# Weighted values of three key tiles issued back to back in a two-layer cross-attention kernel

## The chip, the core and the metric

The kernel runs on one core of a Trainium2 chip. Its engines have a queue of instructions each and meet only at semaphores: TensorE (PE, with its weight loads as PEld), VectorE (DVE), ScalarE (ACT), GpSimd (POOL) and SyncE (SP), which issues most DMAs. The metric is the device time of one launch in microseconds, as the median of repeated runs. Lower is better.

## What is computed

Eight batch elements of 100 rows (D = 256) pass through two gated layers. Each is a cross-attention to 361 context rows with 16 heads of 16 channels and then a mixture of experts. Cut to the attention of one layer:

```python
x = x + tanh(g_xattn[l]) * attention(layernorm(x), ctx)
x = x + tanh(g_ffn[l])   * experts(layernorm(x))

# attention, per batch element and head
logits  = k @ q.T * DEPTH ** -0.5 + (bias if l == 0 else mask * -1e9)   # 100 x 361
weights = softmax(logits)
attn    = weights @ v          # 100 x 16 a head
out     = attn @ wo
```

## The kernel before

**One order for all engines.** Python functions write a list of steps, and each engine walks through the same list and issues its own part of each step. `attention_order` writes the list for the eight elements of one layer (n = 0 to 7 in layer 0, 8 to 15 in layer 1). Nothing reorders it later.

**An element** has 12 units. Unit u handles four heads (group g = u // 3) and one key tile (t = u % 3, of 128, 128 and 105 keys). Its steps are:
- `ST`, scores (lines 703 and 710). TensorE writes keys x queries of four heads into bank U % 2. In layer 0 two more products add the bias (line 703). The row maxima come in through two extra rows of `qm`.
- The exponential (line 946 in layer 0, 948 in layer 1). ScalarE reads the bank and writes `pT`, one of four buffers. It waits until the weighted product of four units ago is done.
- `PV`, weighted values (line 723). Four products of 32 columns each stand side by side in the array (`tile_position=(0, 32*j)`) and accumulate over three key tiles into bank 5. The profile counts eight matmuls for these four f32 products.

**Work for later and earlier elements** lies between the units:
- `SN`, plain scores of one head of element n+1 (line 684), in one of three banks, two heads a unit in units 0 to 7 (from unit 0 to 5 for the first element of a layer, whose next has four heads done ahead). VectorE then takes the row maximum (line 1171, a fused add and maximum that writes its 100 x 361 result to `junk` and only its accumulator to `mx`). The profile shows it as a CUSTOM and a READ_ACCUMULATOR instruction, and the READ_ACCUMULATOR signals. `SN` of head x waits for the maximum of head x-3.
- `MT` in unit 8: the maxima are copied (line 1175), transposed by TensorE (line 691), negated (lines 935 and 1179) and sent by a GpSimd DMA into `qm` for the next element's `ST`.
- `CT`, `KP`, `VP` in units 1, 3 and 10: context transposes, keys and values of element n+2. VectorE makes the low parts (lines 1136, 1144 or 1146) and copies the values.
- `O1`, `O2`, `O3` in units 2, 6 and 9: the output of element n-1 (TensorE lines 732, 739 and 601; VectorE lines 1185, 1186, 1191 and 1198).
These steps share two PSUM banks in turn (`misc`): each waits in `begin` until VectorE is done with the step two before it.

Ahead of a layer's first element, the 16 `SN` of that element are issued in a row, then `MT`, then four `SN` of the next one. The first `ST` waits for the DMA behind `MT`.

Of the kernel before, what the change touches and what calls it, by code (L numbers as in the profile page):

```python
# [16 lines left out]
ALU = mybir.AluOpType  # L17
ACT = mybir.ActivationFunctionType
F32 = mybir.dt.float32
# [5 lines left out]
B, S, D = 8, 100, 256  # L25
NK = 361
KT = [128, 128, NK - 256]
# [12 lines left out]
TILES = (TOP * B * S + E * 127) // 128  # L40
SCORE_ROWS = 98
UNITS = 12

def context(n):
# [4 lines left out]
def attention_order(layer):  # L50

    n0 = layer * B
    order = [("SN", n0, h) for h in range(H)] + [("MT", n0)] + [("SN", n0 + 1, h) for h in range(4)]
    for b in range(B):
        n = n0 + b
        heads = [("SN", n + 1, h) for h in range(4 if b == 0 else 0, H)] if b + 1 < B else []
        for u in range(UNITS):
            order.append(("ST", n, u))
            order += heads[:1]
            if u >= 2:  # L60
                order.append(("PV", n, u - 2))
            order += heads[1:2]
            heads = heads[2:]
            if b >= 1:
                order += {2: [("O1", n - 1)], 6: [("O2", n - 1)], 9: [("O3", n - 1)]}.get(u, [])
            if b + 2 < B:
                transposes, keys, values = context(n + 2)
                order += {1: transposes, 3: keys, 10: values}.get(u, [])
            if u == 8 and b + 1 < B:
                order.append(("MT", n + 1))  # L70
        order += [("PV", n, UNITS - 2), ("PV", n, UNITS - 1), ("OE", n)]
    order += [("O1", n0 + B - 1), ("O2", n0 + B - 1), ("O3", n0 + B - 1)]
    return order

# [62 lines left out]
def gated_layers(nc, x, ctx, fside, mask, g_xattn, g_ffn, w0, f0, w1, f1, out):  # L137

    prep = [("PB", 0), ("PM", 0), ("PC", 0)]
    order = (norm_order(0) + [("AW", 0, c) for c in range(4)] + query_order(0) + sum(context(0), [])  # L140
             + [("PR", 0)] + prep + sum(context(1), []) + attention_order(0)
             + norm_order(1) + ffn0_order()
             + norm_order(2) + query_order(1) + sum(context(B + 1), []) + attention_order(1)
             + norm_order(3) + ffn1_order())

# [8 lines left out]
    def sb(name, shape, dt=F32, stack=None):  # L154
        return (stack or st).enter_context(nc.sbuf_tensor(name, shape, dt))

    def sem(name):
        return st.enter_context(nc.semaphore(name))

    bank = [st.enter_context(nc.psum_tensor(f"bank{i}", [128, 512], F32)) for i in range(8)]  # L160
# [62 lines left out]
    a1 = ExitStack()  # L223
# [1 line left out]
    qs = sb("qs", [96, H // 2, HALF], F32R, a1)  # L225

    qm = [sb(f"qm{i}", [SCORE_ROWS, H, S], F32R, a1) for i in range(3)]
    junk = sb("junk", [S, 2, NK], F32, a1)
    pT = sb("pT", [128, 4, 4 * S], F32, a1)
    pv = sb("pv", [128, 4, S], F32, a1)  # L230
    rden = sb("rden", [S, H], F32, a1)
    an = sb("an", [S, D], F32, a1)
# [68 lines left out]
    sn_ready, max_done, max_twice = sem("sn_ready"), sem("max_done"), sem("max_twice")  # L301
# [285 lines left out]
    def _(pe):  # L587
# [126 lines left out]
        def weighted_values(s):  # L714
            _, n, u = s
            g, t = u // 3, u % 3
            U = UNITS * n + u
            done(("VP", n, 2))
            pe.wait_ge(exp_done, U + 1)
            if u == 0 and n >= 1:  # L720
                pe.wait_ge(pv_out, n)
            for j in range(4):
                ins = pe.matmul(bank[5][32 * j:32 * j + 32, g * S:(g + 1) * S], vA[n % 3][0:KT[t], t, 4 * g + j, :],  # L723
                                pT[0:KT[t], U % 4, j * S:(j + 1) * S], start=(t == 0), stop=(t == 2),
                                tile_position=(0, 32 * j), skip_group_check=True)
            ins.then_inc(pv_done, 1)

# [141 lines left out]
    def _(act):  # L869
# [67 lines left out]
        def exps(s):  # L937
            _, n, u = s
            t = u % 3
            U = UNITS * n + u  # L940
            if U >= 4:
                act.wait_ge(pv_done, U - 3)
            dst = pT[0:KT[t], U % 4]
            act.wait_ge(st_ready, U + 1)
            if n < B:
                act.activation(dst, bank[U % 2][0:KT[t], 0:HALF], ACT.Exp).then_inc(exp_done, 1)  # L946
            else:
                act.activation(dst, bank[U % 2][0:KT[t], 0:HALF], ACT.Exp,  # L948
                               bias=maskT[0:KT[t], t, n - B:n - B + 1]).then_inc(exp_done, 1)
# [78 lines left out]
    def _(dve):  # L1028
# [133 lines left out]
        def maxima(s):  # L1162
            _, n, h = s
            x_ = H * n + h
            dve.wait_ge(sn_ready, x_ + 1)
            if n >= B and h == 0:
                dve.wait_ge(mrow_ready, n - B + 1)
            if x_ >= 2:
                dve.wait_ge(max_done, x_ - 1)
            add = fnat[:] if n < B else mrow[:, n % 2]  # L1170
            dve.tensor_tensor_reduce(junk[:, x_ % 2], bank[2 + x_ % 3][0:S, 0:NK], add, 1.0, -3.0e38, ALU.add, ALU.max,  # L1171
                                     mx[:, n % 2, h:h + 1]).then_inc(max_done, 1)
            if h == H - 1:
                dve.wait_ge(max_done, x_ + 1)
                dve.tensor_copy(mx[:, n % 2, 32:48], mx[:, n % 2, 0:16]).then_inc(max_twice, 1)
# [273 lines left out]
```

## Time and profile before

| | |
|---|---|
| median of 3 runs | 858.56 us (855.35 to 862.0) |
| profiled execution, span | 854.1 us |
| PE busy | 690.2 us (81%), 4890 instructions |
| DVE busy | 550.8 us (64%), 1354 instructions |
| ACT busy | 372.6 us (44%) |
| POOL busy | 237.4 us (28%) |
| chain that ended last, by engine | PE 42%, issue 24%, DVE 18%, ACT 7% |

Times in a timeline are in us from the span's start. A row gives start, duration, engine, line, operation, output and inputs, and how many instructions it merges. In brackets stands how long the engine was idle before it and which instruction released it. Matmuls overlap and their ends are modelled, so for TensorE the distance from start to start is read, not the duration. Layer 0's attention lies at about 61 to 239 us, layer 1's at about 356 to 510 us, and the experts behind each.

### The profile page before, as it was taken

The numbers are of one execution on the slowest core, as the hardware profiler recorded it, in microseconds if no ns is written. First come the engines' busy times: TensorE is split into PE (matmuls) and PEld (weight loads), VectorE is DVE, ScalarE is ACT, GpSimd is POOL, SyncE is SP. The second block draws the span as 40 slices with busy tenths as digits, with TensorE's granted clock in tenths as the row PEclk, the third lists the DMA queues.
The fourth block names the chain that finished last, engine by engine and source line by source line (L and its number), as shares of the span: only waits on it lengthen the run. The fifth ranks groups of instructions, "written<-read, shape, count | busy, mean of one in ns | idle before, by whom it ended". The sixth has DMA issues, their size and how long they took to land.

```text
span 854.1 us, 14917 instructions
## 1 busy us (share of the span) xinstructions
PE 690.2 (81%) x4890; PEld 521.3 (61%) x4890; DVE 550.8 (64%) x1354; ACT 372.6 (44%) x628; POOL 237.4 (28%) x168
## 2 busy tenths in 40 slices
PE   1658999999947995688999974359999999999940
PEld 0646888887726884457777642236767767776730
DVE  5467566666168776456677736626877887787723
ACT  1312444443425332144555552235667566656500
POOL 8011111110000000323322100643454355345424
PEclk9967999999957996779999985567999999999985
DMA  5532352222030020644632200667254215320013
GB/s 143 133 88 51 79 129 70 69 71 47 2 112 1 18 53 0 172 131 102 147 78 62 55 1 4 208 227 232 67 153 148 64 33 167 121 67 21 14 34 94
DMA packets 57662, 74.08 MB, mean 87 GB/s; under 512 B 9032, under 2 KB 51892, under 8 KB 57588
## 3 DMA queue, kind: packets, MB, share of 16 engines
q1 hardware_dynamic: 54516, 69.63, 29.1%
q0 software_dynamic: 3072, 3.49, 1.4%
q8 instruction: 42, 0.69, 0.3%
q14 instruction: 32, 0.26, 0.1%
HBM read 80.09 MB, written 7.83 MB: 103 GB/s over the span
## 4 chain that ended last, share of the span: by engine, by line
PE 42%; issue 24%; DVE 18%; ACT 7%; POOL 4%; DMA 3%; SPq 1%; ACTq 0%; DVEq 0%; POOLq 0%
PE bank L601 20%; DVE e_lo L1330 9%; PE bank L684 5%; ACT e_hi L993 4%; PE bank L723 4%; PE bank L703 4%; PE bank L710 4%; POOL x_slots L571 2%; POOL yk L580 2%; PE bank L845 2%; DVE junk L1171 2%; PE bank L654 1%; DVE h1f L1378 1%; DMA xres<-in_x_dram 1%; PE bank L732 1%
## 5 line engine op out<-in xcount | busy, mean ns | idle before, releaser
L564 POOL TENSOR_TENSOR e_lo<-e_raw,e_hi 128x1024 fp32r<-128x1024 f32 x40 | 112.6, 2832 | 138.8 <-ACT e_hi L993 138.8
L1330 DVE TENSOR_TENSOR e_lo<-e_raw,e_hi 128x1024 fp32r<-128x1024 f32 x80 | 138.0, 1742 | 16.3 <-ACT e_hi L993 16.3
L993 ACT ACTIVATE e_hi<-e_raw 128x1024 fp32r<-128x1024 f32 x120 | 122.4, 1050 | 52.4 <-PE bank L601 35.1
L684 PE MATMUL bank<-ks,qm 96*100 96x362 f32 x256 | 93.0, 392 | 8.5 <-issue 3.6
L525 POOL TENSOR_TENSOR qm<-qs,hmask 96x1600 fp32r<-96x1600 f32 x16 | 45.6, 2851 | 134.8 <-DMA qs<-q_lo 115.0
L946 ACT ACTIVATE pT<-bank 128x400 f32<-128x400 f32 (+1 forms) x96 | 48.4, 504 | 77.2 <-PE bank L710 76.6
L710 PE MATMUL bank<-qm,ks 98*128 98x200 f32 (+1 forms) x384 | 74.7, 277 | 4.6 <-DMA qm<-nm 4.1
L1171 DVE CUSTOM_DVE_ANT_0 junk<-bank,fnat 100x361 f32<-100x361 f32 x128 | 64.2, 532 | 21.7 <-PE bank L684 18.9
L601 PE MATMUL bank<-e_hi,xst_hi 128*128 128x512 f32 x160 | 72.1, 450 | 2.8 <-DVE e_lo L1330 2.3
L723 PE MATMUL bank<-pT,v 128*32 128x100 f32 (+1 forms) x1536 | 69.6, 260 | 4.8 <-ACT pT L948 2.7
L948 ACT ACTIVATE pT<-bank,maskT 128x400 f32<-128x400 f32 (+1 forms) x96 | 56.5, 593 | 38.0 <-PE bank L710 36.2
L541 POOL DMA_DIRECT2D qm<-nm x32 | 16.8, 527 | 201.8 <-DVE nm L1179 201.8
L1171 DVE CUSTOM_DVE_ANT_0 junk<-bank,mrow 100x361 f32<-100x361 f32 x128 | 60.7, 530 | 18.7 <-PE bank L684 13.8
L601 PE MATMUL bank<-e_hi,h_hi 128*128 128x256 f32 (+1 forms) x224 | 66.3, 296 | 7.8 <-DVE h_lo L1311 6.2
L710 PEld LDWEIGHTS bank<-qm,ks 98*128 98x128 f32 (+1 forms) x384 | 65.9, 186 | 9.3 <-issue 7.2
L601 PE MATMUL bank<-e_hi,xst_lo 128*128 128x512 f32 x160 | 64.8, 405 | 0.0
L601 PE MATMUL bank<-e_lo,xst_hi 128*128 128x512 f32 x160 | 64.5, 403 | 0.0
L601 PE MATMUL bank<-e_hi,h_lo 128*128 128x256 f32 (+1 forms) x224 | 63.2, 282 | 0.0
L601 PE MATMUL bank<-e_lo,h_hi 128*128 128x256 f32 (+1 forms) x224 | 63.1, 282 | 0.0
L684 PEld LDWEIGHTS bank<-ks,qm 96*100 96x100 f32 x256 | 43.6, 177 | 30.2 <-issue 15.3
L601 PEld LDWEIGHTS bank<-e_hi,h_hi 128*128 128x128 f32 (+1 forms) x224 | 40.9, 183 | 15.0 <-issue 6.4
L723 PEld LDWEIGHTS bank<-pT,v 128*32 128x32 f32 (+1 forms) x1536 | 30.9, 108 | 30.9 <-issue 16.9
(245 smaller groups left out, 1468.9 us busy)
## 6 DMA issues: line engine op xcount, KB each, us to landing
e_raw<-in_L_ffn_W_dram SPq DMA_DIRECT2D x120, 512.0 KB
ks<-k_hi SPq DMA_DIRECT2D x128, 90.5 KB, 2.2
ks<-k_lo SPq DMA_DIRECT2D x64, 90.5 KB, 2.2
cnat<-in_ctx_dram SPq DMA_DIRECT2D x16, 256.0 KB, 2.8
qs<-q_hi SPq DMA_DIRECT2D x32, 100.0 KB, 2.2
x_slots<-w_raw SPq DMA_DIRECT2D x1, 2560.0 KB, 9.6
xs<-x_slots SPq DMA_DIRECT2D x20, 128.0 KB, 2.4
y_slots<-yo SPq DMA_DIRECT2D x20, 128.0 KB, 2.1
```

The source lines that it names most:

```text
L525: pool.tensor_tensor(qm[n % 3][0:96].rearrange("p (g h) q -> p g h q", h=2), qs[:, :, b % 4 * S:b % 4 * S + S].bitcast(F32).unsqueeze(2).t ...
L564: pool.tensor_tensor(e1[j % 2][1][:, c], e1_raw[:, c], e1[j % 2][0][:, c].bitcast(F32), ALU.subtract)\
L601: ins = pe.matmul(dst, a, b, start=first and i == 0 and j == 0, stop=last and i == len(pairs) - 1 and j == 2)
L684: pe.matmul(bank[2 + x_ % 3][0:S, 0:NK + 1], qm[n % 3][0:96, h, :], ks[n % 3][0:96, h // 2, :], start=True, stop=True).then_inc(sn_ready, 1)
L703: pe.matmul(bank[U % 2][0:KT[t], 0:HALF], part[:, 128 * t:128 * t + KT[t]], ident4[:], start=(i == 0), stop=False)
L710: ins = pe.matmul(bank[U % 2][0:KT[t], c:c + 2 * S], ks[n % 3][:, g2, 128 * t:128 * t + KT[t]], qm[n % 3][:, 2 * g2:2 * g2 + 2, :], start= ...
L723: ins = pe.matmul(bank[5][32 * j:32 * j + 32, g * S:(g + 1) * S], vA[n % 3][0:KT[t], t, 4 * g + j, :], pT[0:KT[t], U % 4, j * S:(j + 1) * ...
L946: act.activation(dst, bank[U % 2][0:KT[t], 0:HALF], ACT.Exp).then_inc(exp_done, 1)
L948: act.activation(dst, bank[U % 2][0:KT[t], 0:HALF], ACT.Exp, bias=maskT[0:KT[t], t, n - B:n - B + 1]).then_inc(exp_done, 1)
L993: act.activation(e1[j % 2][0][:, c], e1_raw[:, c], ACT.Copy).then_inc(r_high, 1)
L1171: dve.tensor_tensor_reduce(junk[:, x_ % 2], bank[2 + x_ % 3][0:S, 0:NK], add, 1.0, -3.0e38, ALU.add, ALU.max, mx[:, n % 2, h:h + 1]).then_ ...
L1330: dve.tensor_tensor(e1[j % 2][1][:, c], e1_raw[:, c], e1[j % 2][0][:, c].bitcast(F32), ALU.subtract)\
```

## The change

Three things change, all in the attention of both layers.
- `attention_order` no longer issues `PV` one unit at a time, two units behind its `ST`. It issues three in a row: units 0 to 2 in unit 4, units 3 to 5 in unit 7, units 6 to 8 in unit 10, and units 9 to 11 at the end as before. In units 4 and 7 the three stand between the unit's two `SN`.
- `pT` has five buffers in place of four. The exponential of unit U waits for the weighted product of unit U-5.
- `junk` has one row buffer in place of two. The maximum of head x now waits for that of head x-1, where it waited for that of x-2.

```diff
+P_BUFS = 5
@@ attention_order
             order.append(("ST", n, u))
             order += heads[:1]
-            if u >= 2:
-                order.append(("PV", n, u - 2))
+            if u >= 4 and u % 3 == 1:
+                order += [("PV", n, u - 4 + i) for i in range(3)]
             order += heads[1:2]
...
-        order += [("PV", n, UNITS - 2), ("PV", n, UNITS - 1), ("OE", n)]
+        order += [("PV", n, UNITS - 3 + i) for i in range(3)] + [("OE", n)]
@@ gated_layers
-    junk = sb("junk", [S, 2, NK], F32, a1)
-    pT = sb("pT", [128, 4, 4 * S], F32, a1)
+    junk = sb("junk", [S, NK], F32, a1)
+    pT = sb("pT", [128, P_BUFS, 4 * S], F32, a1)
@@ weighted_values
-                                pT[0:KT[t], U % 4, j * S:(j + 1) * S], start=(t == 0), stop=(t == 2),
+                                pT[0:KT[t], U % P_BUFS, j * S:(j + 1) * S], start=(t == 0), stop=(t == 2),
@@ exps
-            if U >= 4:
-                act.wait_ge(pv_done, U - 3)
-            dst = pT[0:KT[t], U % 4]
+            if U >= P_BUFS:
+                act.wait_ge(pv_done, U - P_BUFS + 1)
+            dst = pT[0:KT[t], U % P_BUFS]
@@ maxima
-            if x_ >= 2:
-                dve.wait_ge(max_done, x_ - 1)
+            if x_ >= 1:
+                dve.wait_ge(max_done, x_)
             add = fnat[:] if n < B else mrow[:, n % 2]
-            dve.tensor_tensor_reduce(junk[:, x_ % 2], bank[2 + x_ % 3][0:S, 0:NK], add, 1.0, -3.0e38, ALU.add, ALU.max,
+            dve.tensor_tensor_reduce(junk[:], bank[2 + x_ % 3][0:S, 0:NK], add, 1.0, -3.0e38, ALU.add, ALU.max,
                                      mx[:, n % 2, h:h + 1]).then_inc(max_done, 1)
```

The line numbers of the changed kernel are higher by one (723 becomes 724, 1171 becomes 1172). Only TensorE's order changes; the other engines issue the same instructions in the same order.

On TensorE, in units 4 and 5 of an element of layer 0, before:

```order
L703 MATMUL bank<-ident,f_hi 128x400
L703 MATMUL bank<-ident,f_lo 128x400
L710 MATMUL bank<-qm,ks 128x200 x2
L684 MATMUL bank<-ks,qm 100x362
L723 MATMUL bank<-pT,v 32x100 x4
L684 MATMUL bank<-ks,qm 100x362
L703 MATMUL bank<-ident,f_hi 105x400
L703 MATMUL bank<-ident,f_lo 105x400
L710 MATMUL bank<-qm,ks 105x200 x2
L684 MATMUL bank<-ks,qm 100x362
L723 MATMUL bank<-pT,v 32x100 x4
L684 MATMUL bank<-ks,qm 100x362
```

The same two units after the change, still on TensorE:

```order
L704 MATMUL bank<-ident,f_hi 128x400
L704 MATMUL bank<-ident,f_lo 128x400
L711 MATMUL bank<-qm,ks 128x200 x2
L685 MATMUL bank<-ks,qm 100x362
L724 MATMUL bank<-pT,v 32x100 x12
L685 MATMUL bank<-ks,qm 100x362
L704 MATMUL bank<-ident,f_hi 105x400
L704 MATMUL bank<-ident,f_lo 105x400
L711 MATMUL bank<-qm,ks 105x200 x2
L685 MATMUL bank<-ks,qm 100x362 x2
```

Unit 4 now carries the weighted values of three units in one run of twelve products, and unit 5 has none: its two `SN` follow each other.

On TensorE, from the end of unit 7 to `MT` in unit 8 (the product with `mx`), before:

```order
L684 MATMUL bank<-ks,qm 100x362
L723 MATMUL bank<-pT,v 32x100 x4
L684 MATMUL bank<-ks,qm 100x362
L703 MATMUL bank<-ident,f_hi 105x400
L703 MATMUL bank<-ident,f_lo 105x400
L710 MATMUL bank<-qm,ks 105x200 x2
L723 MATMUL bank<-pT,v 32x100 x4
L691 MATMUL bank<-ident,mx 48x100
```

The same place after the change:

```order
L685 MATMUL bank<-ks,qm 100x362
L724 MATMUL bank<-pT,v 32x100 x12
L685 MATMUL bank<-ks,qm 100x362
L704 MATMUL bank<-ident,f_hi 105x400
L704 MATMUL bank<-ident,f_lo 105x400
L711 MATMUL bank<-qm,ks 105x200 x2
L692 MATMUL bank<-ident,mx 48x100
```

Between the last `SN` and `MT` only the scores of unit 8 are left; the weighted values that stood there have moved behind it, into unit 10.

## Rows read from the trace of the kernel before

**Rows 1.** Stretches: one element of layer 0, one of layer 1.
```profile
core 0: us, PE busy (x) PEld busy (x) DVE busy (x) ACT busy (x) POOL busy (x), PEclk, DMA share, GB/s
137.60:159.24 21.64, 21.30 (x214) 17.81 (x210) 13.73 (x47) 8.91 (x19) 4.26 (x4) 1.00 0.29 71
425.74:444.29 18.55, 17.51 (x190) 13.57 (x186) 13.55 (x48) 9.79 (x19) 5.19 (x5) 1.00 0.37 89
```

**Rows 2.** Timeline, TensorE, layer 0: unit 1, which has no weighted values.
```profile
138.62 0.34 PE L703 MATMUL bank<-ident,f_hi 100*128 100x400 f32 x1
...
139.51 0.79 PE L654 MATMUL bank<-ident,cnat 128*128 128x128 f32 x6
```

**Rows 3.** Timeline, TensorE, layer 0: unit 6, with weighted values between two heads.
```profile
126.44 0.34 PE L703 MATMUL bank<-ident,f_hi 100*128 100x400 f32 x1
...
127.27 0.38 PE L723 MATMUL bank<-pT,v 128*32 128x100 f32 x8
127.58 0.41 PE L684 MATMUL bank<-ks,qm 96*100 96x362 f32 x1
127.83 0.34 PE L739 MATMUL bank<-ident,an 100*128 100x100 f32 x2
```

**Rows 4.** Timeline, TensorE: end of an element, units 9, 10 and 11.
```profile
136.47 0.55 PE L723 MATMUL bank<-pT,v 128*32 128x100 f32 x16
137.29 0.38 PE L723 MATMUL bank<-pT,v 105*32 105x100 f32 x8 [0.26 <-ACT pT L946]
137.60 0.46 PE L703 MATMUL bank<-ident,f_hi 100*128 100x400 f32 x1
```

**Rows 5.** Timeline, layer 1: the last two maxima of element 10, and MT.
```profile
436.68 0.53 DVE L1171 CUSTOM_DVE_ANT_0 junk<-bank,mrow 100x361 f32<-100x361 f32 x1
437.13 0.09 DVE L1171 DVE_READ_ACCUMULATOR2_ANT mx<- 100x1 f32 x1
437.13 0.53 DVE L1171 CUSTOM_DVE_ANT_0 junk<-bank,mrow 100x361 f32<-100x361 f32 x1
437.59 0.09 DVE L1171 DVE_READ_ACCUMULATOR2_ANT mx<- 100x1 f32 x1
437.71 0.18 DVE L1175 COPY mx<-mx 100x16 f32<-100x16 f32 x1
438.03 0.25 PE L691 MATMUL bank<-ident,mx 100*48 100x100 f32 x1 [0.53 <-DVE mx L1175]
```

**Rows 6.** Timeline, VectorE, layer 1: where the unbroken chain of maxima begins.
```profile
433.69 0.53 DVE L1171 CUSTOM_DVE_ANT_0 junk<-bank,mrow 100x361 f32<-100x361 f32 x1
...
436.40 0.36 DVE L1191 TENSOR_TENSOR a_lo<-bank,a_hi 128x200 fp32r<-128x200 f32 x1
```

**Rows 7.** Timeline, TensorE, layer 0: last SN of an element, and MT.
```profile
150.84 0.41 PE L684 MATMUL bank<-ks,qm 96*100 96x362 f32 x1
...
152.18 0.25 PE L691 MATMUL bank<-ident,mx 100*48 100x100 f32 x1
```

**Rows 8.** Timeline, layer 0: context low parts on VectorE, and O1 on TensorE.
```profile
140.53 0.97 DVE L1136 TENSOR_TENSOR c_lo<-bank,c_hi 128x361 fp32r<-128x361 f32 x2
...
141.50 0.60 PE L732 MATMUL bank<-ident,pv 128*100 128x128 f32 x4
```

**Rows 9.** Instructions writing `junk`, in the lead-in of layer 0 and of 1.
```profile
L1171 DVE CUSTOM_DVE_ANT_0 junk<-bank,fnat x16: 526/530/531, 61.7 to 68.5; 100x361 f32<-100x361 f32 x16
...
L1171 DVE CUSTOM_DVE_ANT_0 junk<-bank,mrow x16: 528/529/535, 357.7 to 364.5; 100x361 f32<-100x361 f32 x16
```

**Rows 10.** Timeline, TensorE: first scores of layer 0 behind its lead-in.
```profile
73.46 0.72 PE L710 MATMUL bank<-qm,ks 98*128 98x200 f32 x2 [1.29 <-DMA qm<-nm]
```

**Rows 11.** Timeline, last elements: a unit of layer 0, exponentials of layer 1.
```profile
223.30 0.45 PE L703 MATMUL bank<-ident,f_hi 100*128 100x400 f32 x1
...
224.38 0.43 PE L703 MATMUL bank<-ident,f_hi 100*105 100x400 f32 x1
...
497.48 2.69 ACT L948 ACTIVATE pT<-bank,maskT 128x400 f32<-128x400 f32 x4 [0.50 <-PE bank L710]
```

## The prediction

> **What bounds the kernel now.** The change touches only attention, so I first read the stretches, one full element of each layer. In layer 0 TensorE is busy for 21.30 of 21.64 us and VectorE for 13.73. In layer 1 it is 17.51 of 18.55 and 13.55 [rows 1]. Layer 0 is bound by TensorE. In layer 1 TensorE is short of work by 1 us an element, so something else is last for part of it. The timeline says what: in units 0 to 7 VectorE takes 16 maxima besides its other work. In layer 1, where scores need no bias products, its maxima run without a gap from 433.69 on [rows 6], and MT waits 0.53 us for their copy [rows 5]. So a unit on TensorE is worth its full price in layer 0, little in units 0 to 8 of layer 1, and a slower maximum costs most in layer 1.
>
> **Part 1, the grouping.** I price a unit's weighted values by two start-to-start distances in layer 0. A unit with scores and two heads takes 139.51 - 138.62 = 0.89 us without them [rows 2], and 127.83 - 126.44 = 1.39 us with them [rows 3]. A single PV so costs 0.50 us, of which 0.31 pass from its start to the next start [rows 3]; the rest is a late start and a slow matmul behind it. Sixteen matmuls in a row last 0.55 us against 0.38 for eight [rows 3, 4], so a further unit in a run adds 0.17. Its bound from above is the 0.31 to the next start. Below 0.17 I see no reason to go, since that row is already a run. I take 0.17, because the new runs are of the same form as that row. Three singles cost 1.50 and a run of three 0.50 + 0.34 = 0.84, so a run saves 0.66. An element has three new runs (its fourth is there already). That is 2.0 us if TensorE is last everywhere, and 16 elements would give 32 us.
>
> Not all of it arrives, even with the maxima as fast as now. (a) MT. From the last SN to MT pass 152.18 - 150.84 = 1.34 us [rows 7]. It is the latency of maximum, copy and signal, and PV of unit 6 stood inside it. That PV moves behind MT, and the wait stays. So the third run saves 0.50 + 0.50 - 0.84, about 0.15, not 0.66. (b) O1 needs the bank that VectorE frees with the first low part. That part, half of the row of 0.97, ends at 141.02, and O1 starts at 141.50 [rows 8]. Without PV in unit 2 TensorE is there 0.50 earlier, at 141.00; it also needs about 0.1 for the signal, so some 0.1 us is lost.
>
> **Part 2, five buffers.** The exponential of unit 4 has the fifth buffer and does not wait. That of unit 5 needs PV 0, which TensorE issues in unit 4, before the scores that this exponential reads. The later ones stand alike, so this part costs nothing. With four buffers the exponential of unit 4 would stand behind PV 0, one head later than now. ScalarE has that time in layer 0 (8.91 us busy of 21.64 [rows 1]).
>
> **Part 3, one `junk` row.** No row of before has a maximum that waits for the one just ahead of it. The nearest below: maxima in a row start 437.13 - 436.68 = 0.45 us apart, the next one beginning with the READ_ACCUMULATOR of the last [rows 5]. The nearest to the new case is the copy behind the last maximum, which does wait for it on the same engine: it starts 437.71 - 437.13 = 0.58 after that maximum's start [rows 5], 0.03 to 0.04 after the READ_ACCUMULATOR's end. A wait seen from another engine is the far bound: the copy ends at 437.89 and MT starts at 438.03 [rows 5], 0.14 later, which gives 0.68. I take 0.58, so plus 0.125 us for every maximum that finds its data ready. The low end is plus 0, the high one plus 0.23.
>
> Here a page speaks otherwise. The Trainium skill, "VectorE: DVE Perf Modes", section "The DRAIN you can't avoid", says that the pipeline is emptied after each instruction anyway and that a semaphore after each one costs nothing extra. Rows 5 show instructions that overlap by 0.08 us where nothing holds them. By that rule the sum would be that of rival A below.
>
> What the slower maxima do, place by place. Behind each in VectorE's queue stand low parts, reciprocal, the copy of the maxima and `nm`; TensorE waits for them in SN (three banks), O1, the second KP and MT.
> - Lead-in, once a layer. Sixteen maxima start at 61.7 to 68.5 and 357.7 to 364.5, 0.453 apart [rows 9], and MT, its DMA and the first scores hang on them in series [rows 10]. Fifteen steps of 0.125 are +1.9 us, twice.
> - Layer 0, elements 1 to 6. The four maxima ahead of the low parts end 3 x 0.125 = 0.38 later, and so does O1: with (b) it loses 0.4 to 0.5. Two runs give 1.32, less 0.45, and the last maxima start up to 0.1 later than their SN allow, as VectorE is then just behind TensorE: MT comes 0.8 earlier. The third run adds 0.15. That is -0.9 each, -5.4 in all.
> - Layer 1, elements 9 to 14. From 433.69 to MT there are eight maxima and one low part without a gap [rows 5, 6]. Their start hangs on the keys, which TensorE reaches no earlier: two PV less (1.0 us) are eaten by SN and O1 waiting for the maxima ahead. Seven steps of 0.125 make MT 0.87 us late, the third run returns 0.15: +0.7 each, +4.2 in all. The next element's scores come 6 us behind MT (444.29 against 438.03 [rows 1, 5]), so its DMA stays hidden.
> - First elements (0 and 8): heads end in unit 5, and MT waits for nothing. Layer 0 takes three runs, 1.98, less 0.4 for waits at SN: -1.6. In layer 1 exponentials of 2.69 / 4 = 0.67 us pace the units without heads [rows 11], so I take half of the runs' worth, -0.9.
> - Last elements (7 and 15): no heads. A unit takes 1.08 us in layer 0 [rows 11]. Between runs three scores in a row use two banks, and the third waits about 0.3 for an exponential: -0.37 a run, -1.1. In layer 1 the exponentials leave -0.2 a run, -0.6.
>
> **Sum.** Layer 0: 1.9 - 5.4 - 1.6 - 1.1 = -6.2. Layer 1: 1.9 + 4.2 - 0.9 - 0.6 = +4.6. Together -1.6 us. Against the profiled span of 854.1 that gives 852.5. The median of the runs shown is 4.5 above that span, and the change is taken off it: 858.56 - 1.6, about 857 us. The grouping and the single row about cancel, layer 0 gaining what lead-ins and layer 1 lose.
>
> **The rivals.**
> - **A, the wait costs nothing** (plus 0 in part 3), the rule above. For it speaks that the next maximum needs no result of the last; against it the copy's 0.58. Then layer 0 gets 6 x -1.3, -1.65 and -1.1, so -10.6. In layer 1 the keys come about 0.35 earlier for want of two PV, and the maxima with them: 6 x -0.5, -1.0 and -0.6, so -4.6. Sum -15.2: 843 us, faster.
> - **B, the wait costs 0.23** (signal as dear as between engines). Against the forecast each step in an unbroken chain costs 0.1 more: lead-ins 2 x 1.5, layer 1 6 x 0.7, layer 0, where VectorE then is last from the keys on, 6 x 0.6. Sum +10.8: 868 us, slower. It decides once the gap behind READ_ACCUMULATOR is over 0.13 us where I take 0.04. Against it speak rows 5 alone.
> - **C, the grouping does not do what it says**: a further unit in a run costs 0.31. Each run saves 0.28 less. Layer 0 loses 6 x 0.84, 0.84 and about 0.4, layer 1 only 6 x 0.28 (the third run; waits for VectorE hide the others) and 0.4. Sum +8.4: 865 us. For it speaks that matmul ends are modelled, so 0.17 is no start-to-start distance.
>
> **How the numbers follow.** About 1% is what a measurement of this kernel can tell from no change, so under 850 is faster and over 867 is slower. The forecast has 0.62, its own range being 852 to 862 (a quarter of the gains or losses of one layer either way, and the spread of medians). A has 0.15, B 0.10, C 0.13. The range 846 to 866 takes in the forecast, C and the upper edge of A, and leaves out most of A and B, about 0.2. Faster is A and a little of the forecast's edge, 0.17. Slower is B, less its part below 867, and some of C, 0.10. The rest, 0.73, is within 1%.
>
> **What would show the steps right or wrong.** Maxima in a row start 0.57 to 0.58 apart, and each lead-in is about 1.9 us longer. Matmuls of line 724 stand in runs of 24, about 0.72 long, the next start some 0.65 behind the first. An element of layer 0 takes about 20.7 in place of 21.64 us, one of layer 1 about 19.3 in place of 18.55. MT waits longer for the copy, by 0.5 us or so in layer 0. If layer 1 is not longer, part 3 is wrong; if layer 0 is shorter by 1.3 or more, its waits are.

## The result, and the profile after

The changed kernel takes 886.17 us, the median of 4 runs (881.76 to 888.5), against 858.65 us (855.35 to 862.0) for the kernel before. The ratio is 1.032, with a 95% interval of 1.0275 to 1.0365. The prediction of 857 us, within 846 to 866, was wrong: the change makes the kernel 3.2% slower. The profiled executions have spans of 886.8 and 854.1 us, 32.7 apart. Single executions of a kernel can be over 1.5% longer than its fastest one; medians and ratios leave those out (two of the four of fill_pe, one of ten each of bufs_only and swap_waits_mt), but the profiles of fill_pe and swap_waits_mt are of such executions.

The page of the kernel after, first the busy times, then the granted clock in 40 slices and the chain that ended last, by engine and by line:

```profile
span 886.8 us, 14917 instructions
PE 702.9 (79%) x4890; PEld 541.2 (61%) x4890; DVE 560.7 (63%) x1354; ACT 372.3 (42%) x628; POOL 237.1 (27%) x168
...
PEclk9966999999858987589898965555999999999985
...
PE 48%; DVE 27%; issue 9%; ACT 8%; POOL 4%; DMA 3%; SPq 1%; DVEq 0%; ACTq 0%; POOLq 0%
```

VectorE's share of the chain has gone from 18% to 27%, and the same 4890 TensorE instructions are busy for 702.9 us instead of 690.2. So there are two things to look for: a wait for VectorE, and a reason for the same matmuls to last longer.

Stretches of the kernel after: the first lead-in, layer 0 from its first copy of the maxima to its last evacuation of weighted values, the same of layer 1, and the rest (the experts of layer 1). Then one element of each layer, and 6 us of the element of layer 1:

```profile
core 0: us, PE busy (x) PEld busy (x) DVE busy (x) ACT busy (x) POOL busy (x), PEclk, DMA share, GB/s
61.30:72.16 10.86, 7.36 (x14) 2.81 (x13) 8.66 (x33) 0.00 (x0) 0.00 (x0) 0.65 0.39 90
72.16:233.85 161.69, 149.09 (x1572) 131.66 (x1572) 95.11 (x324) 66.54 (x142) 25.51 (x22) 0.97 0.27 65
368.23:531.39 163.16, 140.91 (x1380) 113.64 (x1380) 99.15 (x331) 74.94 (x143) 32.64 (x28) 0.84 0.28 66
531.39:886.80 355.41, 277.97 (x1314) 193.96 (x1314) 233.97 (x326) 174.64 (x236) 147.27 (x72) 0.84 0.31 99
117.83:139.35 21.52, 19.88 (x214) 17.78 (x210) 13.90 (x47) 8.87 (x19) 4.39 (x4) 1.00 0.44 106
412.68:435.37 22.69, 19.65 (x189) 16.13 (x186) 14.63 (x48) 9.79 (x19) 6.04 (x5) 0.85 0.50 116
426.96:433.10 6.14, 6.14 (x47) 5.67 (x47) 2.45 (x6) 1.44 (x3) 2.19 (x3) 0.50 0.44 100
```

The same four stages of the kernel before:

```profile
61.65:69.03 7.38, 5.70 (x14) 2.28 (x13) 7.35 (x33) 0.00 (x0) 0.00 (x0) 0.86 0.54 124
69.03:233.60 164.57, 160.10 (x1572) 131.67 (x1572) 93.77 (x324) 66.97 (x143) 25.51 (x22) 0.97 0.26 64
365.06:505.07 140.01, 128.09 (x1380) 97.56 (x1380) 92.53 (x331) 75.26 (x144) 32.98 (x28) 0.97 0.34 83
505.07:854.10 349.03, 270.94 (x1314) 190.25 (x1314) 233.98 (x326) 174.22 (x236) 147.29 (x72) 0.86 0.32 101
```

Set against the terms of the sum:

| stage | before | after | difference | predicted |
|---|---|---|---|---|
| two lead-ins | 7.38, 7.39 | 10.86, 10.86 | +7.0 | +3.8 |
| layer 0, elements | 164.57 | 161.69 | -2.9 | -8.1 |
| layer 1, elements | 140.01 | 163.16 | +23.2 | +2.7 |
| experts of layer 1 | 349.03 | 355.41 | +6.3 | 0 |
| start and experts of layer 0 | | | -0.9 | 0 |
| sum | | | +32.7 | -1.6 |

(The stretches are cut at rounded times, so a last digit can differ by one.) Most of the miss is in layer 1. Its granted clock is 0.84 there, where it was 0.97. With one more us of VectorE's time an element (14.63 against 13.55 in [rows 1]) the element takes 22.69 us, not 18.55.

Instructions that write `junk` in the first lead-in, of the kernel after ([rows 9] of before):

```profile
L1172 DVE CUSTOM_DVE_ANT_0 junk<-bank,fnat x16: 525/535/536, 61.3 to 71.6; 100x361 f32<-100x361 f32 x16
```

Fifteen steps take 10.3 us, 0.685 each by the unrounded starts, against 0.453 before and a forecast of 0.58. The timeline of layer 1 shows the same spacing in element 10, at the last two maxima for element 11, then `MT` and what follows it on TensorE ([rows 5] of before are the same place one element later: the last two maxima for element 12, taken in element 11, and not those of element 10):

```profile
425.25 0.52 DVE L1172 CUSTOM_DVE_ANT_0 junk<-bank,mrow 100x361 f32<-100x361 f32 x1
425.70 0.08 DVE L1172 DVE_READ_ACCUMULATOR2_ANT mx<- 100x1 f32 x1
425.93 0.54 DVE L1172 CUSTOM_DVE_ANT_0 junk<-bank,mrow 100x361 f32<-100x361 f32 x1
426.39 0.08 DVE L1172 DVE_READ_ACCUMULATOR2_ANT mx<- 100x1 f32 x1
426.51 0.18 DVE L1176 COPY mx<-mx 100x16 f32<-100x16 f32 x1
426.83 0.33 PE L692 MATMUL bank<-ident,mx 100*48 100x100 f32 x1 [1.51 <-DVE mx L1176]
426.96 0.72 PE L711 MATMUL bank<-qm,ks 98*128 98x200 f32 x2
...
429.27 1.23 PE L724 MATMUL bank<-pT,v 128*32 128x100 f32 x24
430.43 0.58 PE L602 MATMUL bank<-w_hi,c_hi 128*128 128x256 f32 x1
```

Three things are to be seen. The next maximum starts 0.15 after the end of the READ_ACCUMULATOR (425.78 to 425.93), while the copy, which also waits for a maximum just ahead of it, starts 0.04 after one (426.47 to 426.51). `MT` waits 1.51 us where it waited 0.53. And behind `MT` TensorE runs at half its clock, 1.2 GHz in place of 2.4: the last of the stretches above has a clock of 0.50, and the run of 24 takes 1.23 us where it takes 0.72 in layer 0.

TensorE in layer 0, after: `O1`, a run of 24 with the head behind it, and `MT` ([rows 3, 7, 8] of before):

```profile
121.98 0.64 PE L733 MATMUL bank<-ident,pv 128*100 128x128 f32 x4 [0.54 <-DVE c_lo L1137]
...
126.22 0.72 PE L724 MATMUL bank<-pT,v 128*32 128x100 f32 x24
126.88 0.41 PE L685 MATMUL bank<-ks,qm 96*100 96x362 f32 x1
...
132.41 0.25 PE L692 MATMUL bank<-ident,mx 100*48 100x100 f32 x1 [0.83 <-DVE mx L1176]
```

The grouping behaves as forecast: 24 matmuls last 0.72 us, and the head behind them starts 0.66 after them. But `O1` waits for VectorE for 0.54 and `MT` for 0.83, and the element takes 21.52 us for a forecast of 20.7.

### The profile page after: what moved, and what is told of

It reads as the page before. It is cut to its first block, busy times and chain, and to the rows that moved or that the text cites. A ratio compares the mean times of both kernels' runs of the same rounds, so it can differ in the third digit from the quotient of the medians.

```text
span 886.8 us, 14917 instructions
## 1 busy us (share of the span) xinstructions
PE 702.9 (79%) x4890; PEld 541.2 (61%) x4890; DVE 560.7 (63%) x1354; ACT 372.3 (42%) x628; POOL 237.1 (27%) x168
## 4 chain that ended last, share of the span: by engine, by line
PE 48%; DVE 27%; issue 9%; ACT 8%; POOL 4%; DMA 3%; SPq 1%; DVEq 0%; ACTq 0%; POOLq 0%
PE bank L602 27%; DVE e_lo L1331 9%; DVE junk L1172 8%; ACT e_hi L994 4%; PE bank L711 4%; PE bank L704 4%; PE bank L724 3%; PE bank L685 3%; POOL x_slots L572 2%; PE bank L846 2%; POOL yk L581 2%; PE bank L637 1%; DVE h1f L1379 1%; PE bank L733 1%; PE bank L655 1%
## 5 line engine op out<-in xcount | busy, mean ns | idle before, releaser
L1172 DVE CUSTOM_DVE_ANT_0 junk<-bank,mrow 100x361 f32<-100x361 f32 x128 | 68.3, 533 | 30.1 <-PE bank L685 16.0
L1172 DVE CUSTOM_DVE_ANT_0 junk<-bank,fnat 100x361 f32<-100x361 f32 x128 | 68.3, 533 | 29.8 <-PE bank L685 17.8
L711 PE MATMUL bank<-qm,ks 98*128 98x200 f32 (+1 forms) x384 | 78.7, 292 | 3.0 <-DMA qm<-nm 2.7
L602 PE MATMUL bank<-e_hi,xst_hi 128*128 128x512 f32 x160 | 74.5, 465 | 2.2 <-DVE e_lo L1331 1.6
L711 PEld LDWEIGHTS bank<-qm,ks 98*128 98x128 f32 (+1 forms) x384 | 70.2, 201 | 8.2 <-issue 5.6
L602 PE MATMUL bank<-e_hi,xst_lo 128*128 128x512 f32 x160 | 66.8, 418 | 0.0
L602 PE MATMUL bank<-e_lo,xst_hi 128*128 128x512 f32 x160 | 66.6, 417 | 0.0
L724 PE MATMUL bank<-pT,v 128*32 128x100 f32 (+1 forms) x1536 | 54.2, 271 | 4.6 <-ACT pT L949 2.5
L1012 ACT ACTIVATE h1f<-bank 128x512 f32<-128x512 f32 x40 | 23.7, 592 | 60.0 <-PE bank L837 60.0
```

What stands on the lines that cost most here:

```text
L602: ins = pe.matmul(dst, a, b, start=first and i == 0 and j == 0, stop=last and i == len(pairs) - 1 and j == 2)
L711: ins = pe.matmul(bank[U % 2][0:KT[t], c:c + 2 * S], ks[n % 3][:, g2, 128 * t:128 * t + KT[t]], qm[n % 3][:, 2 * g2:2 * g2 + 2, :], start= ...
L1172: dve.tensor_tensor_reduce(junk[:], bank[2 + x_ % 3][0:S, 0:NK], add, 1.0, -3.0e38, ALU.add, ALU.max, mx[:, n % 2, h:h + 1]).then_inc(max_ ...
```

## The experiments

One theory for the miss was that a maximum behind another costs 0.23 us more, and that TensorE's clock, which falls behind the longer waits, adds to it. Against it stood that the single row itself is slow (a write behind a write of the same place), or that the grouping is dearer than it looked. Ten kernels were run, each beside runs of the kernel before on its chip:

| run | what it is | median us | ratio to before | interval |
|---|---|---|---|---|
| one_row | single row alone | 899.12 | 1.048 | 1.042 to 1.053 |
| pure_wait | after, two rows, same wait | 886.12 | 1.028 | 1.020 to 1.035 |
| group_2rows | after, two rows, old wait | 850.39 | 0.988 | 0.984 to 0.993 |
| bufs_only | five buffers alone | 857.73 | 0.998 | 0.994 to 1.002 |
| swap_waits | after, two waits swapped | 861.6 | 1.002 | 1.000 to 1.005 |
| one_row_swap | one_row, waits swapped | 877.25 | 1.020 | 1.016 to 1.024 |
| fill_pe | after, TensorE filled | 872.33 | 1.015 | 1.008 to 1.022 |
| group_2rows_fill | group_2rows, filled | 848.03 | 0.989 | 0.984 to 0.995 |
| group_2rows_mt | group_2rows, two units ahead of `MT` | 843.82 | 0.982 | 0.979 to 0.984 |
| swap_waits_mt | swap_waits, the same | 852.06 | 0.991 | 0.987 to 0.995 |

### The two parts of the change alone

**one_row** takes back the grouping and the fifth buffer and keeps the single row with its wait:

```diff
-            if u >= 4 and u % 3 == 1:
-                order += [("PV", n, u - 4 + i) for i in range(3)]
+            if u >= 2:
+                order.append(("PV", n, u - 2))
...
-        order += [("PV", n, UNITS - 3 + i) for i in range(3)] + [("OE", n)]
+        order += [("PV", n, UNITS - 2), ("PV", n, UNITS - 1), ("OE", n)]
...
-    pT = sb("pT", [128, P_BUFS, 4 * S], F32, a1)
+    pT = sb("pT", [128, 4, 4 * S], F32, a1)
```

> The order and the four buffers of before, with only the one junk row and its wait. Theory 1, the wait itself is what costs: maxima in a row start 0.68 us apart in place of 0.45, as in the changed kernel. The two lead-ins give 2 x 3.5 = 7 us, elements 9 to 14 at least 8 x 0.23 = 1.8 us each, 11 in all, and more if TensorE then waits long enough for its granted clock to fall in layer 1. So 876 to 890 us, and layer 1 elements of 20.5 us or more against 18.5. Theory 2, the grouping is what costs (units without weighted values let TensorE run dry): only the lead-ins are longer, 866 us, and layer 1 elements stay at 18.5 to 19 us at full clock.

Measured: 899.12 us, +4.8%, which is Theory 1 and above its range of 876 to 890. Its maxima in the lead-in are spaced as after (61.7 to 72.0 us, 0.685 each), and its lead-ins take 10.86 and 10.87 us. One of its elements in layer 0, and the elements of layer 1:

```profile
134.64:156.64 22.00, 21.53 (x209) 17.78 (x210) 13.92 (x47) 8.94 (x20) 3.88 (x3) 1.00 0.30 73
374.37:541.67 167.30, 149.80 (x1380) 111.87 (x1380) 98.99 (x331) 75.63 (x144) 32.74 (x28) 0.84 0.27 65
```

The single row and its wait alone cost more than the whole change, and layer 1 loses 27.3 us of it (167.30 against 140.01) at the same clock of 0.84. The grouping is no part of the loss; it gives back 13 us of it.

**group_2rows** keeps grouping and buffers and gives the maxima two rows and their old wait. Two rows and five buffers don't fit in the memory together, so the rows lie in `xn`, a tile that attention doesn't use:

```diff
-    junk = sb("junk", [S, NK], F32, a1)
+    junk = xn[:].rearrange("s c d -> s (c d)")
...
-            if x_ >= 1:
-                dve.wait_ge(max_done, x_)
+            if x_ >= 2:
+                dve.wait_ge(max_done, x_ - 1)
```

> The changed kernel with two junk rows and the old wait (the rows lie in xn, which attention does not use). Theory 1, the wait is what costs: maxima start 0.45 apart, the granted clock in layer 1 stays at 1.00, and the grouping gives what it does without the wait: 6 x 1.3 + 1.65 + 1.1 in layer 0, 6 x 0.5 + 1.0 + 0.6 in layer 1, together 15 us, so 843 us. Theory 2, the grouping is what costs: over 870 us, with layer 1 elements over 21 us.

Measured: 850.39 us, 1.2% faster than before, and 7 us above the 843 of Theory 1. Stretches: layer 0's elements, those of layer 1, the rest, one element of each layer:

```profile
68.80:223.24 154.44, 148.10 (x1572) 131.80 (x1572) 90.74 (x324) 66.61 (x143) 25.51 (x22) 0.97 0.28 68
354.89:493.57 138.68, 119.99 (x1380) 97.58 (x1380) 92.70 (x331) 74.99 (x144) 32.37 (x28) 0.96 0.35 86
493.57:850.60 357.03, 279.66 (x1314) 196.11 (x1314) 234.01 (x326) 174.26 (x236) 146.99 (x72) 0.83 0.30 99
...
127.04:147.46 20.42, 19.77 (x210) 17.73 (x210) 13.29 (x47) 8.89 (x20) 3.88 (x3) 1.00 0.31 76
447.02:464.92 17.90, 16.36 (x186) 13.51 (x186) 13.62 (x48) 9.81 (x19) 5.05 (x4) 1.00 0.30 72
```

Layer 0 gains 10.1 us (164.57 to 154.44), where rival A had worked out 10.6. Layer 1 gains 1.3 of A's 4.6. From `MT` to `MT` its full elements take 17.9 to 18.0, for 18.5 before, but for the first, 19.3 (before 18.9), and the third, 19.5, in which TensorE waits 1.39 us for `qm`, GpSimd's masked queries:

```profile
417.33 0.55 PE L685 MATMUL bank<-ks,qm 96*100 96x362 f32 x2 [1.39 <-POOL qm L526]
```

And 8.0 us go back to the experts of layer 1 (357.03 against 349.03), which nothing in the code of this version touches. These two profiled executions are only 3.5 us apart, the medians 9.2, so the profiles show less of the gain than the runs do. For layer 0 the grouping's price in the prediction was right.

**bufs_only** is before's order with five buffers, and two rows in `xn` with the old wait:

```diff
-            if u >= 4 and u % 3 == 1:
-                order += [("PV", n, u - 4 + i) for i in range(3)]
+            if u >= 2:
+                order.append(("PV", n, u - 2))
...
-    junk = sb("junk", [S, NK], F32, a1)
+    junk = xn[:].rearrange("s c d -> s (c d)")
```

> The order of before, with five buffers of exponentials and two junk rows (in xn): the changed kernel's buffers without its grouping and without its wait. If the fifth buffer hides a wait that counted, it is faster than before by more than 2 us; by the prediction's part 2 it is the same, 859 us, and all of what group_2rows gained (9 us) is the grouping.

Measured: 857.73 us, ratio 0.998: no difference. The fifth buffer alone is worth nothing, as forecast, and rows in `xn` are as good as rows of their own.

### The row or the wait

**pure_wait** is the kernel after with two alternating rows in `xn`, but still the wait for the maximum just ahead:

```diff
-    junk = sb("junk", [S, NK], F32, a1)
+    junk = xn[:].rearrange("s c d -> s (c d)")
...
-            dve.tensor_tensor_reduce(junk[:], bank[2 + x_ % 3][0:S, 0:NK], add, 1.0, -3.0e38, ALU.add, ALU.max,
+            dve.tensor_tensor_reduce(junk[:, x_ % 2 * NK:x_ % 2 * NK + NK], bank[2 + x_ % 3][0:S, 0:NK], add, 1.0, -3.0e38, ALU.add, ALU.max,
```

> group_2rows (850.4 us, two junk rows) with the changed kernel's wait of every maximum for the one just ahead, the rows still alternating. If the wait as such is what costs, maxima start 0.68 us apart and the time is that of the changed kernel, 886 us. If part of the cost is that one row is written by every maximum, the time lies clearly below, under 878 us.

```profile
L1172 DVE CUSTOM_DVE_ANT_0 xn<-bank,fnat x16: 524/535/535, 60.8 to 71.1; 100x361 f32<-100x361 f32 x16
```

Measured: 886.12 us, the same as after, with the same spacing of 0.685 us in its lead-in. No instruction writes where the one ahead of it wrote, and still the whole price is there. It is the wait.

**swap_waits** is the kernel after with two lines in another order. The maximum of head x has two waits, for its scores and for the maximum ahead:

```diff
+            if x_ >= 1:
+                dve.wait_ge(max_done, x_)
             dve.wait_ge(sn_ready, x_ + 1)
             if n >= B and h == 0:
                 dve.wait_ge(mrow_ready, n - B + 1)
-            if x_ >= 1:
-                dve.wait_ge(max_done, x_)
```

> The changed kernel, with the wait for the maximum ahead written before the wait for the scores, so that the maximum's own instruction carries the wait for the scores and the other stands on an instruction of its own in front of it. If the 0.14 us between the READ_ACCUMULATOR's end and the next maximum come from how the two waits are carried, maxima start about 0.58 apart, the lead-ins shrink by 1.5 us each and the whole by 8 us or more, to 878 or less. If they are the price of any wait of a maximum on the one ahead, the spacing stays 0.68 and the time 886.

```profile
64.21 0.08 DVE L1172 DVE_READ_ACCUMULATOR2_ANT mx<- 100x1 f32 x1
64.33 0.53 DVE L1172 CUSTOM_DVE_ANT_0 junk<-bank,fnat 100x361 f32<-100x361 f32 x1
64.79 0.08 DVE L1172 DVE_READ_ACCUMULATOR2_ANT mx<- 100x1 f32 x1
64.90 0.53 DVE L1172 CUSTOM_DVE_ANT_0 junk<-bank,fnat 100x361 f32<-100x361 f32 x1
```

The maxima now start 0.04 after the READ_ACCUMULATOR, 0.57 apart, nearly the copy's 0.58 that the prediction had taken. The median is 861.6 us, 24.6 less than after by swapping two lines. Its lead-ins take 9.21 us each (+1.8, forecast +1.9), its elements of layer 0 21.02 (forecast 20.7). In layer 1, one element behind an `MT` wait of 1.16 us, and the one behind it:

```profile
418.33:439.19 20.86, 18.01 (x186) 14.92 (x186) 14.63 (x48) 9.80 (x19) 5.05 (x4) 0.92 0.29 73
439.19:458.29 19.10, 16.53 (x186) 13.54 (x186) 14.38 (x48) 9.86 (x19) 5.05 (x4) 1.00 0.34 77
```

Both have that wait, but only the first shows the lower clock. The second, with the clock at 1.00, takes 19.10 us for a forecast of 18.55 + 0.7 = 19.25. So for a full element the forecast was right at this spacing where the clock held. Layer 1 as a whole takes 10.2 us more than before, for a forecast of 2.7. Most of the rest lies where the clock fell: two elements are 2.0 and 2.3 us longer from `MT` to `MT`, and the end, behind the last `MT`, 3.0. But two stretches from `MT` to `MT` are 1.4 us longer at a clock of 1.00 (20.3 for 18.9 us and 17.2 for 15.8), which the clock does not explain.

**one_row_swap** is one_row with the two lines swapped in the same way:

```diff
+            if x_ >= 1:
+                dve.wait_ge(max_done, x_)
             dve.wait_ge(sn_ready, x_ + 1)
...
-            if x_ >= 1:
-                dve.wait_ge(max_done, x_)
```

> The order and the four buffers of before, one junk row, and the wait for the maximum ahead written first, as in swap_waits. With the run of one_row (899 us at a spacing of 0.68) it gives the price of the wait in the old order at a spacing of 0.58. If the cost of a maximum is in proportion to the spacing, the time lies half way, at 875 to 880. If what matters is how far TensorE's waits push its granted clock down, the loss is much less than half: 862 to 870, with the clock in layer 1's elements near 1.00.

Measured: 877.25 us, half way as by proportion; the granted clock of layer 1's elements is 0.91 and not near 1.00. With before's order the swap is worth 21.9 us (899.12 to 877.25), with the new order 24.6. At each spacing of the maxima the grouping gains: 8 us at 0.45 (858.65 to 850.39), 16 at 0.57 (877.25 to 861.6), 13 at 0.685 (899.12 to 886.17).

### The clock

**fill_pe** keeps what every engine of the kernel after waits for and gives TensorE products to do in these waits that nothing reads (in layer 1, from the heads of its second element on, which are issued in the first): two ahead of the wait of each `SN` of heads 9 to 15, sixteen ahead of `MT`. To make room for them, the wait of an `SN` for the maximum three heads back now stands behind its two others.

```diff
+        def fill(n, count):
+            for _ in range(count):
+                pe.matmul(bank[5][0:S, 400:512], qm[n % 3][0:96, 0, :], ks[n % 3][0:96, 0, 0:112],
+                          start=True, stop=True, skip_group_check=True)
...
+            pe.wait_ge(qm_ready, n + 1)
+            pe.wait_ge(ks_loaded[n % 3], 16 * 12 * (n // 3 + 1))
+            if n > B and h >= 9:
+                fill(n, 2)
             if x_ >= 3:
                 pe.wait_ge(max_done, x_ - 2)
-            pe.wait_ge(qm_ready, n + 1)
-            pe.wait_ge(ks_loaded[n % 3], 16 * 12 * (n // 3 + 1))
...
+            if n > B:
+                fill(n, 16)
```

> The changed kernel with added matmuls of 112 columns that nobody reads, in layer 1 from element 9's successors on: two ahead of the wait of each SN of heads 9 to 15, sixteen ahead of the wait of each MT (about 0.05 us each at full clock, so some 0.8 us of the 1.5 us wait of MT). VectorE's work and waits are as in the changed kernel. If the fall of the granted clock in layer 1 comes from TensorE's waits, the clock there stays at 1.00 or nearly, elements 10 to 14 take 20 to 20.5 us in place of 21.5 to 22.7, and the time is about 876. If it does not hang on that, the clock is as before (0.85 to 0.92) and the added work makes it 886 or more.

Measured: 872.33 us, 13.8 less than after for more work. The spread of its runs is wide (868.93 to 883.69), and the profile is of the longest, so its elements say more than its median. The other order of an `SN`'s waits is not what helps: layer 0, which has that order and no filling, takes 21.5 us an element as after. One element of layer 1:

```profile
430.04:449.96 19.92, 18.71 (x218) 16.11 (x217) 14.38 (x48) 9.81 (x19) 5.05 (x4) 1.00 0.35 89
```

Four elements in a row take 19.9 to 20.3 us, where the same four of after take 21.6 to 22.7. That is rival B's 18.55 + 1.4 = 19.95, so B's price alone is what an element costs when the clock holds. From the copy of the maxima in element 8 to that in element 14, six elements on, before takes 109.4 us, fill_pe 120.6 and after 129.5. Of the 20.1 more of after, 8.4 are B's price (6 x 1.4), and 11.7 are left, of which filling alone gives back 8.9. (The element ahead of these six, which carries the first filling, takes 19.0 us from `MT` to `MT` for 15.7 in after.) In the stretch of layer 1's elements TensorE is at half clock for 51.3 us of the kernel after, 27.4 of fill_pe, 26.1 of swap_waits, 10.2 of group_2rows and 9.2 of before.

The Trainium skill, "TensorE: Matmul & The Clock Gate", section "Part 1: The HAM clock gate", says that the gate is set by how busy the array has lately been. The rows of fill_pe agree: the same waits with something in them leave the clock at 1.00.

**group_2rows_fill** puts twelve such products ahead of each `MT` of group_2rows, where `MT` waits only about 0.74 us:

```diff
+            if n > B:
+                fill(n, 12)
```

> group_2rows with twelve added matmuls of 112 columns that nobody reads ahead of the wait of each MT in layer 1 (about 0.6 us, in a wait of 0.75 us). It asks how much of what the grouping lacks (9 us gained in place of the 15 worked out) is lost to the granted clock in layer 1. If that is it, no element of layer 1 is at half clock and the time is 847 or less; if not, 850 as without them.

Measured: 848.03 us (ratio 0.989 against 0.988 without): no difference. It lies between the two times of the text above; in group_2rows, too, no element of layer 1 behind the first shows half clock, so there was nothing to give back. Its layer 1 takes 138.8 us and the experts behind it 357.3, as without the products. Waits this short need no filling, and the longer experts are not made by the waits of `MT`.

### A version that is faster

**group_2rows_mt** takes back one detail of the grouping. The run of units 6 to 8, which the change moved behind `MT`, is split: units 6 and 7 stand ahead of `MT` in unit 8, where VectorE's latency hides them, and 8 to 11 come at the end.

```diff
-            if u >= 4 and u % 3 == 1:
+            if u in (4, 7):
                 order += [("PV", n, u - 4 + i) for i in range(3)]
             order += heads[1:2]
+            if u == 8:
+                order += [("PV", n, 6), ("PV", n, 7)]
...
-        order += [("PV", n, UNITS - 3 + i) for i in range(3)] + [("OE", n)]
+        order += [("PV", n, i) for i in range(8, UNITS)] + [("OE", n)]
```

> group_2rows (850.4 us) with the weighted values of units 6 and 7 in unit 8, between its scores and MT, and those of units 8 to 11 at the end, four runs as before. They fill TensorE's wait ahead of MT (0.75 us in layer 1). Where MT's wait is filled the elements 1 to 6 and 9 to 14 are shorter by up to 0.4 us each: 846 us, and the granted clock of layer 1 stays at 1.00. If the four units at the end wait longer for exponentials instead, 850 us or more.

Timeline around `MT` in layer 0, and the elements of layers 0 and 1:

```profile
145.10 0.35 PE L713 MATMUL bank<-qm,ks 98*105 98x200 f32 x2
145.38 0.55 PE L726 MATMUL bank<-pT,v 128*32 128x100 f32 x16
145.87 0.27 PE L694 MATMUL bank<-ident,mx 100*48 100x100 f32 x1
...
68.77:218.16 149.39, 146.11 (x1572) 130.41 (x1572) 90.57 (x324) 66.59 (x143) 25.51 (x22) 0.97 0.29 70
349.66:490.76 141.10, 122.78 (x1380) 100.88 (x1380) 92.84 (x331) 75.12 (x143) 32.41 (x28) 0.93 0.35 85
```

Measured: 843.82 us, 1.8% faster than before and the fastest of all. `MT` waits for nothing in layer 0, and the layer is 5.0 us shorter than in group_2rows, 0.8 an element. In layer 1 the expectation of a clock of 1.00 missed: it is 0.93, and the layer is 2.4 us longer. `MT` waits only 0.27 us there, but TensorE waits for other things, for keys (`ks`) and for `qm`, and the clock goes to half in the first of these waits and right behind the second:

```profile
375.69 0.59 PE L687 MATMUL bank<-ks,qm 96*100 96x362 f32 x1 [3.19 <-DMA ks<-k_hi]
414.28 0.56 PE L687 MATMUL bank<-ks,qm 96*100 96x362 f32 x2 [1.44 <-POOL qm L528]
...
373.90:380.70 6.80, 5.01 (x22) 4.75 (x23) 3.90 (x15) 2.07 (x4) 0.22 (x1) 0.50 0.14 41
414.80:418.20 3.40, 3.40 (x17) 2.96 (x16) 2.87 (x11) 2.06 (x4) 0.00 (x0) 0.50 0.03 7
```

So it need not be the wait of `MT`. In group_2rows the same `qm` wait, 1.39 us, left the clock at 1.00. Why the wait for keys is 3.19 us here was not followed up. The experts behind the layer took 4.6 less.

**swap_waits_mt** does the same in swap_waits:

```diff
+            if u == 8:
+                order += [("PV", n, 6), ("PV", n, 7)]
```

> swap_waits (861.6 us, one junk row, spacing 0.58) with the weighted values of units 6 and 7 ahead of MT, as in group_2rows_mt, which gained 6.6 us on group_2rows by it. The wait ahead of MT is longer here (1.16 us in layer 1), so at least as much can be filled: 850 to 855 us, if TensorE's granted clock in layer 1 then stays at full more of the time. If VectorE is last there and the clock does not matter, what is filled into the wait moves nothing in layer 1: 858 or more.

Measured: 852.06 us, 9.5 less than swap_waits. With one scratch row, for whoever can't spare a second, the change is 0.9% faster than before if the waits are swapped and two units stand ahead of `MT`.

## Why the prediction was wrong

- **Part 3, the price of the wait, failed.** The prediction took 0.58 us from maximum to maximum, by the copy that waits for a maximum [rows 5]. It is 0.685, the upper bound, at which rival B stood: 868 us.
- **A cost that was in no term: the clock.** The prediction carried the price through at a clock of 1.00, B's too. The elements of layer 1 became 23.2 us longer, and B's terms there (2.7 and 6 x 0.7) make 6.9. Of the other 16.3, some 12 lie in six elements, where TensorE falls to half clock behind waits of 1.5 us and more, and fill_pe gives 8.9 of them back by filling alone. Some 4 lie behind the last `MT`, where the clock is at half for 13.6 us; no run shows what these alone would be at full clock.
- **The experts of layer 1**, to which the sum gave nothing, are 6.3 us longer. All profiled versions that change the grouping or the wait show 3 to 8 us more here, with 107 to 123 us at half clock against 101 in before and 102 in bufs_only. It is no effect of the buffers (bufs_only 350.3 us) nor of `MT`'s waits in layer 1 (group_2rows_fill 357.3). What sets it stays open; each is a single profiled execution.
- **Part 1, the grouping, was right in its price.** A run of 24 lasts 0.72 us and passes its turn on after 0.66, for a forecast of 0.72 and 0.65. Without the wait layer 0 gains 10.1 us for the 10.6 of rival A; layer 1 gains 1.3 for 4.6, where a wait for `qm` makes one element 1.6 longer than its neighbours. Rival C is out. That the third run saves little because `MT` then waits, and that `O1` waits for the low part, was seen as well: 0.83 and 0.54 us.
- **Part 2, the buffers, was right**: 857.73 against 858.53 us in the runs beside it, in the order of before. With the new order the fifth buffer was in every run.
- **The lead-in, right but for the price**: +3.5 us each at 0.685, +1.8 at 0.57, for +1.9 forecast. **Layer 0** shrank by 2.9 for 8.1, of which B's price is 3.6; the other 1.6 stay open. swap_waits has -6.5.
- **Rival A**, the wait at no cost, is out. The Trainium skill, "VectorE: DVE Perf Modes", section "The DRAIN you can't avoid", says that a semaphore behind each operation costs nothing extra. Here every maximum signals in all kernels, and a wait for the one ahead costs 0.12 or 0.23 us on each maximum that finds its data ready, since without it they overlap (0.45 from start to start, 0.53 long); pure_wait shows the price with nothing else changed.

The uncertainty was put in the wrong place too. The bounds of part 3 lay 0.10 and 0.13 us from the value taken, and a chain of maxima multiplies that. B's 0.10 was too little for a case that hung on a form of wait which no row showed, and its 868 us left out that longer waits bring their own clock.

## What to carry to other kernels

Before a wait is priced by another instruction's row, look at which wait the instruction carries: write the one that ends last first, so that the instruction carries it itself; two swapped lines were worth 24.6 us of 886 here. A wait between neighbours on one engine takes away their overlap, so a second scratch row (1.4 KB a partition here, which a tile idle at the time may lend) can be worth more than what takes its place. And where TensorE is to wait longer, price its clock as well: put work that is due anyway into the wait, as units 6 and 7 ahead of `MT` do (9.5 us in swap_waits_mt).
